# The gated convolution in 2 row tiles by 4 column tiles over whole rows, and filter matrices built by GpSimd

## The chip, the cores and the metric

The kernel runs on the 8 NeuronCores of one Trainium2 chip. Each core has TensorE (PE, matrix products into PSUM), VectorE (DVE), ScalarE (ACT), GpSimd (POOL), SyncE (SP, which here only issues DMAs) and 16 DMA engines that move data between the device memory and the on-chip SBUF of 128 partitions. The metric is the device time of the slowest core in microseconds; less is better. Before the change it is 1629.09 us (median of 3 runs, 1627.45 to 1632.19).

## The reference

The input `x` is (8, 512, 128, 128) float32. Layer 0 makes from it a grouped convolution with stride 2, clusters the 256 resulting channels of image 0 with K-means, averages the channels of each cluster for every image, fits a two-part mixture to these averages, derives a gate per cluster and adds the gated, upsampled result back. Layer 1 is a separable upsampling filter, a leaky ReLU and a separable downsampling filter (12 taps each). Cut to what matters:

```python
x = conv_general_dilated(sx, w_down, window_strides=(2, 2), padding=((1, 1), (1, 1)),
                         feature_group_count=256)             # two channels in, one out, 3x3
labels = kmeans(normalised x[0], K=8, 10 iterations)          # image 0 alone
v5 = mean of x over the channels of each (sorted) cluster     # (8, 8, 64, 64)
mu, var = gmm_fit(v5, N=2, 10 EM iterations)
gate = sigmoid(...)[:, slabel]
up = repeat(gate * x + x, 2, axis=1) * w_up
x = bilinear_up_x2(up) + sx                                   # layer 0
x = x + bias                                                  # layer 1
x = fir(fir(x, 2 * up_filter, up=2)); x = leaky_relu(x, 0.2) * sqrt(2)
x = fir(fir(x, down_filter, down=2))
```

## The kernel before

Each core computes one image, its own (`in_x_own`). Since the clusters come from image 0, every core also convolves image 0 (`in_x_first`). The program has two blocks. `clusters_and_means` holds both convolutions, K-means and the cluster means; `mixture_and_resample` holds the mixture fit and then the long part, 256 channel pairs that go through upsampling, leaky ReLU and downsampling. A barrier stands between the two blocks.

**The loads and the convolution.** An image is loaded in 8 pieces (`t`), each of 256 input channels by 33 input rows (2 MB per half, `h`), into one of three buffers `rows`. A piece has the two halves `h`, and each half is 8 DMAs of 256 KB (L262, L265): partitions of odd number take the odd input rows, partitions of even number the even ones, so that the stride of 2 over the rows lies in the partitions. A DMA thus writes 64 partitions that are spread over all 128, in pieces of one row (512 B). SP issues all loads of both images in one order, then the small filters and the stores of the own convolution (L285); a buffer is taken again when `conv_mm` says that its convolution is done.

PE convolves a half piece as one unit (`conv_group`, L295 to L317): 6 groups of 4 matmuls, each from all 128 partitions (64 input channels by 2 row parities) to 32 output channels, in 4 column tiles of the array, 512 output pixels wide. Units of image 0 are followed by transposes and Gram products (L336, L345). Units of the own image are put between the steps of K-means (4 groups in each iteration from the third) and after it (`own_groups`, L323). ACT copies each unit out of PSUM (L468, L491); after the last one stand the products with the cluster matrix (L423), a copy (L495), transposes (L434) and the copy into `data` (L501), and the first block ends.

**The filter matrices.** The second block starts with a load of 3 MB of constants (`taps`, L829). ACT scales an identity by each tap (L1024), PE multiplies it with that tap's 0/1 matrix and sums in PSUM (`filter_taps`, L918, 6 taps after each of the first four EM iterations), and ACT and DVE split the results into a high and a low part (L1035 to L1037, L1174, L1175). The EM iteration itself is a chain on DVE with one PE product per iteration (L953), behind which `filter_taps` is queued on PE.

What sets the order around the change is the program text of each engine alone: each of the five instruction streams is written out by hand and waits on named semaphores.

## Time and profile before

| | |
|---|---|
| median of 3 runs | 1629.09 us |
| the profiled execution | 1630.06 us |
| its span (core 5, the slowest of 8; they span 1618.7 to 1627.3) | 1627.3 us |
| PE busy | 1488.0 us (91%) |
| DVE, ACT, POOL busy | 986.0, 836.8, 560.2 us |
| moved by DMA | 150.34 MB, 92 GB/s on average |

The span is the time from the first to the last instruction on the profiled core; the 2.8 us between it and the execution's own time lie outside. Engine times are the union of the busy times of their instructions. A float32 matmul of the program stands as two records in the trace, so the 24 matmuls of one unit are 48 records. In the slices of the span that the profile prints, the DMA engines are 80 to 99% busy at 215 to 256 GB/s in the first seven slices (0 to 285 us), and 10 to 20% busy later.

### The profile page before, as it was taken

To read this page: it belongs to the slowest core of one execution; us is meant where nothing else is said; L and a number is where in the kernel's file an instruction comes from. 1 tells how busy PE (TensorE), PEld (TensorE's weight loads), DVE (VectorE), ACT (ScalarE), POOL (GpSimd) and SP (SyncE) were. 2 spreads that over 40 slices of the span, in tenths; PEclk is the share of its full clock that TensorE was granted. 3 is DMA by queue.
4 is the path that set the end of the run, shared out by engine and by line. 5 is a ranking of instruction groups with operands and counts; after the bars stand their busy time and mean duration, and the time that the engine had idled before them with its cause. 6 is when DMAs were issued, how large, how long until landed. Compare 5 with 4: busy or idle time off the path is not lost.

```text
span 1627.3 us, 30729 instructions; the slowest of 8 cores (1618.7 to 1627.3 us)
## 1 busy us (share of the span) xinstructions
PE 1488.0 (91%) x10827; PEld 1245.0 (77%) x10827; DVE 986.0 (61%) x2065; ACT 836.8 (51%) x1710; POOL 560.2 (34%) x905
## 2 busy tenths in 40 slices
PE   5888799550799999999999999999999999999998
PEld 1333443130699999999999999999999999999998
DVE  1111440368676666676677667666767667667665
ACT  0111011121466666666666666666666666666665
POOL 0000000001444444444444444444444444444441
PEclk9999799765799999999999999999999999999999
DMA  8899989940022222222222222222222222222101
GB/s 215 234 236 234 239 231 233 256 107 0 1 67 72 71 56 56 56 66 59 57 56 56 56 70 70 70 56 56 56 69 56 56 56 56 56 73 74 38 27 40
DMA packets 241958, 150.34 MB, mean 92 GB/s; under 512 B 24208, under 2 KB 223888, under 8 KB 241680
## 3 DMA queue, kind: packets, MB, share of 16 engines
q1 hardware_dynamic: 241808, 148.39, 34.6%
q8 instruction: 88, 1.44, 0.4%
q14 instruction: 62, 0.51, 0.1%
HBM read 110.62 MB, written 37.75 MB: 91 GB/s over the span
## 4 chain that ended last, share of the span: by engine, by line
PE 74%; issue 3%; DVE 2%; DMA 1%; ACT 0%; POOL 0%; DVEq 0%; POOLq 0%
PE bank L990 28%; PE twin L978 11%; PE bank L1000 11%; PE twin L968 11%; PE bank L978 11%; PE bank L936 2%; DMA taps<-in_consts 1%; PE bank L926 0%; DVE maha L1152 0%; DVE prod L1165 0%; DVE sums L1169 0%; DVE wdiff L1148 0%; POOL lift L898 0%; ACT sq L1044 0%; DVE diff L1139 0%
## 5 line engine op out<-in xcount | busy, mean ns | idle before, releaser
L990 PE MATMUL bank<-down_t,leaky 128*128 128x128 f32 x4096 | 498.3, 275 | 0.2 <-DVE leaky L1234 0.2
L990 PEld LDWEIGHTS bank<-down_t,leaky 128*128 128x128 f32 x4096 | 477.3, 191 | 0.6 <-issue 0.4
L905 POOL TENSOR_TENSOR x_l<-x_sum,x_h 128x256 fp32r<-128x256 f32 x256 | 188.6, 737 | 674.6 <-ACT x_h L1068 674.6
L1234 DVE SCALAR_TENSOR_TENSOR leaky<-twin,slope_t 128x512 f32<-128x512 f32 x256 | 177.1, 692 | 309.2 <-ACT slope_t L1081 309.2
L1074 ACT ACTIVATE dn_h<-bank 128x512 fp32r<-128x512 f32 x256 | 154.0, 602 | 304.0 <-PE bank L990 304.0
L313 PE MATMUL twin<-rows,conv_wts 128*32 128x512 f32 (+3 forms) x1536 | 195.1, 650 | 39.7 <-DMA rows<-in_x_first 37.4
L1241 DVE TENSOR_TENSOR up_l<-twin,up_h 128x512 fp32r<-128x512 f32 x256 | 177.1, 692 | 58.6 <-ACT up_h L1062 33.4
L1225 DVE SCALAR_TENSOR_TENSOR x_sum<-lift,coef,img 128x128 f32<-128x128 f32 x512 | 194.1, 419 | 0.0
L1062 ACT ACTIVATE up_h<-twin 128x512 fp32r<-128x512 f32 x256 | 153.8, 601 | 54.6 <-PE twin L968 51.6
L1234 DVE SCALAR_TENSOR_TENSOR leaky<-bank,slope_t 128x512 f32<-128x512 f32 x256 | 177.1, 692 | 0.6 <-ACT slope_t L1081 0.6
L1247 DVE TENSOR_TENSOR dn_l<-bank,dn_h 128x512 fp32r<-128x512 f32 x256 | 174.3, 681 | 1.6 <-ACT dn_h L1074 1.6
L1081 ACT ACTIVATE slope_t<-twin 128x512 f32<-128x512 f32 x256 | 153.3, 599 | 29.1 <-PE twin L978 2.7
L1081 ACT ACTIVATE slope_t<-bank 128x512 f32<-128x512 f32 x256 | 153.7, 600 | 23.1 <-PE bank L978 0.7
L313 PEld LDWEIGHTS twin<-rows,conv_wts 128*32 128x32 f32 x1536 | 50.8, 113 | 148.1 <-issue 119.8
L968 PE MATMUL twin<-up_h,x_h 128*128 128x256 f32 x512 | 156.6, 306 | 2.8 <-POOL x_l L905 2.8
L1000 PE MATMUL bank<-dn_h,down_h 128*128 128x256 f32 x512 | 143.9, 281 | 0.7 <-DVE dn_l L1247 0.7
L879 POOL TENSOR_TENSOR img<-img,bias_all 128x512 f32<-128x512 f32 x128 | 133.4, 1042 | 29.1 <-DMA img<-in_x_own 29.1
L1000 PE MATMUL bank<-dn_l,down_h 128*128 128x256 f32 x512 | 143.3, 280 | 0.0
L1000 PE MATMUL bank<-dn_h,down_l 128*128 128x256 f32 x512 | 143.3, 280 | 0.0
L968 PE MATMUL twin<-up_l,x_h 128*128 128x256 f32 x512 | 142.9, 279 | 0.0
L968 PE MATMUL twin<-up_h,x_l 128*128 128x256 f32 x512 | 141.7, 277 | 0.0
L978 PE MATMUL twin<-up_h 128*128 128x512 f32 x256 | 123.7, 483 | 1.4 <-DVE up_l L1241 1.4
(212 smaller groups left out, 2301.5 us busy)
## 6 DMA issues: line engine op xcount, KB each, us to landing
out<-res SPq DMA_DIRECT2D x64, 512.0 KB, 3.6
rows<-in_x_first SPq DMA_DIRECT2D x104, 256.0 KB, 6.3
rows<-in_x_own SPq DMA_DIRECT2D x104, 256.0 KB, 6.1
rows<-in_x_first SPq DMA_DIRECT2D x24, 288.0 KB, 6.4
rows<-in_x_own SPq DMA_DIRECT2D x24, 288.0 KB, 5.9
conv_dram<-own_px SPq DMA_DIRECT2D x8, 512.0 KB, 14.6
low<-conv_dram SPq DMA_DIRECT2D x32, 128.0 KB, 4.0
taps<-in_consts SPq DMA_DIRECT2D x1, 3072.0 KB, 23.1
```

What stands on the lines that cost most here:

```text
L313: mm = pe.matmul(acc[PART_OUT * j:PART_OUT * (j + 1), r0:, w0:], conv_wts[:, cb * PARTS + j, 3 * above + kw, :], rows[b][:, j, s0:s0 + HAL ...
L905: nc.gpsimd.tensor_tensor(x_l[u % 3][:], x_sum[u % 3][:], x_h[u % 3][:].bitcast(F32), ALU.subtract).then_inc(x_low, 1)
L968: mm = pe.matmul(u1_acc[:, i * UH:(i + 1) * UH], part[u % 3][:, i, :], filt[:], start=(n == 0), stop=(n == 2))
L978: mm = pe.matmul(u2_acc[k][:], filt[:, k * P:(k + 1) * P], part[u % 2][:], start=(n == 0), stop=(n == 2))
L990: mm = pe.matmul(d1_acc[u % 2][:, at:at + W], leaky[u % 2][k][:, i, j * P:(j + 1) * P], down_t[:, k, :], start=(k == j == i == 0), stop=(k ...
L1000: mm = pe.matmul(d2_acc, filt[:, j, :], part[u % 3][:, j, :], start=(j == n == 0), stop=(j == 1 and n == 2))
L1074: nc.scalar.activation(dn1_h[u % 3][:].rearrange("p j w -> p (j w)"), d1_acc[u % 2][:], ACT.Copy).then_inc(d1_high, 1)
L1081: nc.scalar.activation(slope_t[k][:], u2_acc[k][:], ACT.Copy, scale=SLOPE * GAIN).then_inc(slope_out, 1)
L1225: ins = v.scalar_tensor_tensor(out=x_sum[u % 3][:, i, :], in0=lift[q % 2][:, n, :], scalar=coef[:, c:c + 1], in1=img[q % IMGS][:, 2 * n + ...
L1234: v.scalar_tensor_tensor(out=leaky[u % 2][k][:].rearrange("p i h -> p (i h)"), in0=u2_acc[k][:], scalar=GAIN, in1=slope_t[k][:], op0=ALU.m ...
L1241: v.tensor_tensor(up1_l[u % 2][:], u1_acc[:], up1_h[u % 2][:].bitcast(F32), ALU.subtract).then_inc(u1_low, 1)
L1247: v.tensor_tensor(dn1_l[u % 3][:].rearrange("p j w -> p (j w)"), d1_acc[u % 2][:], dn1_h[u % 3][:].bitcast(F32).rearrange("p j w -> p (j w ...
```

## The change

One piece of input (`k`) is now 16 input rows of all 512 channels, 4 MB in place of 4 MB plus an edge row, and gives 8 output rows of all 256 output channels. Partition `p` of the lower half (0 to 63) takes channels 0 to 255, the upper half (64 to 127) channels 256 to 511, in 4 sets of 64 (`c`). A DMA loads 8 contiguous rows, 4 KB in one piece, of 64 partitions and 4 sets: 1 MB, 4 DMAs in a piece in place of 16. The row above a piece is not loaded again; POOL copies it from the buffer of the piece before (`copy_edge`). The first matmul groups need the middle and lower rows, the last three the upper ones with the copied edge.

The convolution is 9 groups (3x3) of 8 matmuls in each piece: 64 partitions to 32 channels, 2 row tiles by 4 column tiles of the array; the two row tiles write different PSUM banks. An image takes 72 groups in place of 96. The first and the last piece are convolved in two halves of 4 output rows.

The filter matrices are no longer made by PE, ACT and DVE in the second block. Two small matrices of indices (256 KB, `filter_at`) are loaded after the first piece, and POOL builds the filters beside the first convolution, tap by tap: compare with the tap's number, multiply with the tap, add. The 3 MB load, the 24 scaled identities, the 24 products and the split on ACT and DVE are gone. `cm` now lies in the Gram buffers, and some PSUM banks have changed places.

The core of the diff, the loads:

```diff
                 block = own.enter_context(nc.Block())
 
@@ -253,88 +256,131 @@
                 def _(sp):
                     def load_half(t, h):
 
-                        n, b = t % UB, t % ROW_BUFS
-                        cb, row = n % CB, n // CB * QR
-                        src = (x_first, x_own)[t // UB].rearrange("(j q) (r t) w -> j t q r w", q=PART_IN, t=2)
-                        lo = (9 if h else 1 if row == 0 else 0)
-                        hi = (SLOTS if h else 9)
-                        for j in range(PARTS):
-                            sp.dma_start(rows[b][1:P:2, j, lo:hi, :],
-                                         src[cb * PARTS + j, 1, :, row - 1 + lo:row - 1 + hi, :]).then_inc(loaded[b][h], 16)
-                            low = max(lo, 1)
-                            sp.dma_start(rows[b][0:P:2, j, low:hi, :],
-                                         src[cb * PARTS + j, 0, :, row - 1 + low:row - 1 + hi, :]).then_inc(loaded[b][h], 16)
-
+                        k, b = t % CHUNKS, t % ROW_BUFS
+                        src = (x_first, x_own)[t // CHUNKS].rearrange("(a c p) h w -> a p c h w", a=2, c=PARTS)
+                        lo = 1 + CROWS * h
+                        for a in range(2):
+                            sp.dma_start(rows[b][ROW_TILE * a:ROW_TILE * (a + 1), :, lo:lo + CROWS, :],
+                                         src[a, :, :, 2 * CROWS * k + lo - 1:2 * CROWS * k + lo - 1 + CROWS, :]).then_inc(loaded[b][h], 16)
+
...
-                    for t in range(2 * UB):
-                        if t == CB:
-                            sp.wait_ge(edge_cleared, ROW_BUFS)
+                    for t in range(ALL):
                         if t >= ROW_BUFS:
-                            sp.wait_ge(conv_mm, 2 * (t - ROW_BUFS + 1))
+                            sp.wait_ge(conv_mm, t - ROW_BUFS + 1)
                         load_half(t, 0)
+                        if t >= ROW_BUFS:
+                            sp.wait_ge(edge_copied, edges(t - ROW_BUFS + 1))
                         load_half(t, 1)
-                    sp.dma_start(up_f[:], up_filter.rearrange("(o t) -> o t", o=1).to_broadcast([P, FT])).then_inc(small_loaded, 16)
-                    sp.dma_start(down_f[:], down_filter.rearrange("(o t) -> o t", o=1).to_broadcast([P, FT])).then_inc(small_loaded, 16)
-                    sp.dma_start(wc_all[:].rearrange("p k n -> p (k n)"), w_conv.rearrange("k n -> (k n)").rearrange("(o t) -> o t", o=1).to_broadcast([P, K * N])).then_inc(small_loaded, 16)
-                    for n in range(UB):
-                        cb, q = n % CB, n // CB
-                        sp.wait_ge(own_ready, 2 * (n + 1))
-                        sp.dma_start(conv_dram[cb * P:(cb + 1) * P, q * QR * WO:(q + 1) * QR * WO],
-                                     own_px[:, cb, q * QR * WO:(q + 1) * QR * WO]).then_inc(conv_stored, 16)
+                        if t == 0:
+                            sp.dma_start(up_f[:], up_filter.rearrange("(o t) -> o t", o=1).to_broadcast([P, FT])).then_inc(small_loaded, 16)
+                            sp.dma_start(down_f[:], down_filter.rearrange("(o t) -> o t", o=1).to_broadcast([P, FT])).then_inc(small_loaded, 16)
+                            sp.dma_start(filter_at[:].rearrange("p k o -> p (k o)"), consts[:, n_small:n_small + 2 * UH]).then_inc(small_loaded, 16)
+                    sp.dma_start(wc_all[:].rearrange("p k n -> p (k n)"), w_conv.rearrange("k n -> (k n)").rearrange("(o t) -> o t", o=1).to_broadcast([P, K * N])).then_inc(wc_loaded, 16)
```

POOL:

```diff
-                    for b in range(ROW_BUFS):
-                        nc.gpsimd.memset(rows[b][:, :, 0, :], 0.0).then_inc(edge_cleared, 1)
+                    def copy_edge(t):
+
+                        b = (t - 1) % ROW_BUFS
+                        pool.wait_ge(loaded[b][1], 16 * 2 * ((t - 1) // ROW_BUFS + 1))
+                        if t >= ROW_BUFS:
+                            pool.wait_ge(conv_mm, t - ROW_BUFS + 1)
+                        nc.gpsimd.tensor_copy(rows[t % ROW_BUFS][:, :, 0, :], rows[b][:, :, SLOTS - 1, :]).then_inc(edge_copied, 1)
+
...
+                    def add_tap(k, t):
+                        acc = (up_t[:], down_t[:].rearrange("p j o -> p (j o)"))[k]
+                        if t >= 3 or k and t:
+                            pool.wait_ge(filter_step, filter_done(k, t - 2) if t >= 2 else filter_done(0, FT - 1))
+                        nc.gpsimd.tensor_scalar(one_tap[t % 2][:] if t else acc, filter_at[:, k, :], float(t), (up_f, down_f)[k][:, t:t + 1],
+                                                ALU.is_equal, ALU.mult).then_inc(filter_step, 1)
+                        if t:
+                            pool.wait_ge(filter_step, filter_done(k, t) - 1)
+                            nc.gpsimd.tensor_tensor(acc, acc, one_tap[t % 2][:], ALU.add).then_inc(filter_step, 1)
+
+                    for t in range(1, ALL):
+                        if t % CHUNKS:
+                            copy_edge(t)
+                        if t == 1:
+                            pool.wait_ge(small_loaded, 16 * 3)
+                            nc.gpsimd.tensor_scalar(up_f[:], up_f[:], 2.0, None, ALU.mult).then_inc(filter_step, 1)
+                            pool.wait_ge(filter_step, 1)
+                        if t <= 6:
+                            for i in range(4 * (t - 1), 4 * t):
+                                add_tap(*divmod(i, FT))
+                        if t == 6:
+                            pool.wait_ge(filter_step, filter_done(1, FT - 1))
+                            nc.gpsimd.tensor_copy(up_h[:], up_t[:]).then_inc(filter_step, 1)
+                            nc.gpsimd.tensor_copy(down_h[:], down_t[:]).then_inc(filter_step, 1)
+                            pool.wait_ge(filter_step, filter_done(1, FT - 1) + 2)
+                            nc.gpsimd.tensor_tensor(up_l[:], up_t[:], up_h[:].bitcast(F32), ALU.subtract).then_inc(filter_step, 1)
+                            nc.gpsimd.tensor_tensor(down_l[:], down_t[:], down_h[:].bitcast(F32), ALU.subtract).then_inc(filter_step, 1)
+                    pool.wait_ge(filter_step, filter_done(1, FT - 1) + 4)
```

PE's convolution and the removed filter products:

```diff
-                    def conv_group(k, g):
-
-                        t, h = divmod(k, 2)
-                        n, b = t % UB, t % ROW_BUFS
-                        cb, top = n % CB, n // CB == 0 and h == 0
-                        if k == 0 and g == 0:
-                            pe.wait_ge(edge_cleared, ROW_BUFS)
+                    def conv_group(k, g, r_lo=0, r_hi=CROWS):
...
+                        b, top = k % ROW_BUFS, k % CHUNKS == 0
+                        kh, kw = (1, 2, 0)[g // 3], (1, 0, 2)[g % 3]
                         if g == 0:
-                            pe.wait_ge(loaded[b][h], 16 * 2 * PARTS * (t // ROW_BUFS + 1))
-                            if k - 2 >= CHUNKS:
...
-                        kw, above = (1, 0, 2)[g % 3], g >= 3
-                        r0, w0, c0 = int(top and above), int(kw == 0), (1, 0, 1)[kw]
-                        s0 = HALF * h + r0 + (0 if above else 1)
-                        acc = bank[k % 2].rearrange("p (r w) -> p r w", r=HALF)
-                        for j in range(PARTS):
-                            mm = pe.matmul(acc[PART_OUT * j:PART_OUT * (j + 1), r0:, w0:], conv_wts[:, cb * PARTS + j, 3 * above + kw, :],
-                                           rows[b][:, j, s0:s0 + HALF - r0, c0:c0 + 2 * (WO - w0) - 1:2],
...
-                        if g == GROUPS - 1:
+                            for h in range(r_lo * 2 // CROWS, r_hi * 2 // CROWS):
+                                pe.wait_ge(loaded[b][h], 16 * 2 * (k // ROW_BUFS + 1))
...
+                        if g == 6 and not top:
+                            pe.wait_ge(edge_copied, edges(k))
+                        r0, w0, c0 = max(r_lo, int(top and kh == 0)), int(kw == 0), (1, 0, 1)[kw]
+                        s0 = 2 * r0 + kh
+                        for c in range(PARTS):
+                            for a in range(2):
+                                acc = bank[2 * (k % 2) + a].rearrange("p (r w) -> p r w", r=CROWS)
+                                mm = pe.matmul(acc[PART_OUT * c:PART_OUT * (c + 1), r0:r_hi, w0:],
+                                               conv_wts[ROW_TILE * a:ROW_TILE * (a + 1), c, 3 * kh + kw, :],
+                                               rows[b][ROW_TILE * a:ROW_TILE * (a + 1), c, s0:s0 + 2 * (r_hi - r0) - 1:2, c0:c0 + 2 * (WO - w0) - 1:2],
+                                               start=(g == 0), stop=(g == GROUPS - 1), skip_group_check=True)
+                        if g == GROUPS - 1 and r_hi == CROWS:
...
-                    sp.dma_start(taps[:].rearrange("p k t o -> p (k t o)"), consts[:, n_small:n_small + 2 * FT * UH]).then_inc(taps_loaded, 16)
...
-                    def filter_taps(r):
-
-                        if r == 0:
-                            pe.wait_ge(taps_loaded, 16)
-                        for i in range(F_STEP):
-                            g = r * F_STEP + i
-                            k, t = divmod(g, FT)
-                            pe.wait_ge(f_diag_ready, g + 1)
-                            pe.matmul(bank[7][:, k * UH:(k + 1) * UH], f_diag[i][:], taps[:, k, t, :],
-                                      start=(g == 0), stop=(t == FT - 1), skip_group_check=True).then_inc(f_mm, 1)
-
                     def lin(q):
...
-                        if r < F_ROUNDS:
-                            filter_taps(r)
-                        if r == F_ROUNDS:
+                        if r == 4:
...
-                    pe.wait_ge(f_low, 2)
```

SP's stream, the start of before. Each of these rows is one of the 256 KB loads into `rows`; 64x8x128 is partitions by rows by row width:

```order
L268 DMA cst<-in_consts 128x896
L271 DMA taps_in<-in_L_conv_w_down 64x8x9 x2
L262 DMA rows<-in_x_first 64x8x128
L265 DMA rows<-in_x_first 64x8x128
L262 DMA rows<-in_x_first 64x8x128
```

SP's stream now, down to the end of the first block:

```order
L268 DMA taps_in<-in_L_conv_w_down 64x4x9 x2
L270 DMA cst<-in_consts 128x894
L263 DMA rows<-in_x_first 64x4x1024 x4
L279 DMA up_f<-in_L_conv_up_filter 128x12
L280 DMA down_f<-in_L_conv_down_filter 128x12
L281 DMA filter_at<-in_consts 128x512
L263 DMA rows<-in_x_first 64x4x1024 x28
L263 DMA rows<-in_x_own 64x4x1024 x32
L282 DMA wc_all<-in_L_conv_w_conv 128x16
L286 DMA conv_dram<-own_px 128x1024 x8
```

The 256 loads of before are 64, each of 4 sets by 1024 elements, and the indices of the filters stand behind the first four.

PE's stream at the end of the first block and the start of the second, before. L313 is the convolution, L423 and L434 the means and their transposes, L953 the EM product, L926 the filter products:

```order
L313 MATMUL twin<-rows,conv_wts 32x512 [waits own_ready,loaded0_1]
L313 MATMUL twin<-rows,conv_wts 32x512 x3
L313 MATMUL twin<-rows,conv_wts 32x8x63 x4
L313 MATMUL twin<-rows,conv_wts 32x512 x8
L313 MATMUL twin<-rows,conv_wts 32x8x63 x4
L313 MATMUL twin<-rows,conv_wts 32x512 x4
L423 MATMUL bank<-own_px,sohp 32x256 [waits own_ready]
...
L953 MATMUL bank<-sums,ones 128x34 [waits summed]
L926 MATMUL bank<-taps,f_diag 128x256 [waits f_diag_ready,taps_loaded]
L926 MATMUL bank<-taps,f_diag 128x256 [waits f_diag_ready] x5
L953 MATMUL bank<-sums,ones 128x34 [waits summed]
```

The same places now. L353 is the convolution (here the second half of the last piece), L470 and L479 the means and transposes, L948 the EM product:

```order
L353 MATMUL bank<-rows,conv_wts 32x256 [waits loaded0_1]
L353 MATMUL bank<-rows,conv_wts 32x256 x7
L353 MATMUL bank<-rows,conv_wts 32x4x63 x8
L353 MATMUL bank<-rows,conv_wts 32x256 x16
L353 MATMUL bank<-rows,conv_wts 32x4x63 x8
L353 MATMUL bank<-rows,conv_wts 32x256 x8
L353 MATMUL bank<-rows,conv_wts 32x256 [waits edge_copied]
L353 MATMUL bank<-rows,conv_wts 32x256 x7
...
L470 MATMUL bank<-own_px,sohp 32x256 [waits own_ready]
...
L948 MATMUL bank<-sums,ones 128x34 [waits summed] x5
```

After the last transfer stand 72 matmuls of 256 columns in place of 24 of 512, and no product waits for a constant between the EM products.

## Rows read from the trace of the kernel before

**Rows 1.** The profile page, engines and granted clock in 40 slices of the span.

```profile
PE   5888799550799999999999999999999999999998
PEclk9999799765799999999999999999999999999999
DMA  8899989940022222222222222222222222222101
GB/s 215 234 236 234 239 231 233 256 107 0 1 67 72 71 56 56 56 66 59 57 56 56 56 70 70 70 56 56 56 69 56 56 56 56 56 73 74 38 27 40
```

**Rows 2.** PE over time: start us, us, instructions [idle before, ended by].

```profile
24.79 5.70 PE L313 MATMUL twin<-rows,conv_wts 128*32 128x512 f32 x48 [0.78 <-DMA rows<-in_x_first]
...
33.86 6.87 PE L313 MATMUL twin<-rows,conv_wts 128*32 128x512 f32 x48 [2.77 <-DMA rows<-in_x_first]
...
291.95 5.65 PE L313 MATMUL twin<-rows,conv_wts 128*32 128x512 f32 x48 [1.60 <-DMA rows<-in_x_own]
...
298.77 1.56 PE L313 MATMUL twin<-rows,conv_wts 128*32 128x512 f32 x12 [0.74 <-DMA rows<-in_x_own]
```

**Rows 3.** DMA issues of the page: KB each, us to landing.

```profile
rows<-in_x_first SPq DMA_DIRECT2D x104, 256.0 KB, 6.3
rows<-in_x_own SPq DMA_DIRECT2D x104, 256.0 KB, 6.1
rows<-in_x_first SPq DMA_DIRECT2D x24, 288.0 KB, 6.4
rows<-in_x_own SPq DMA_DIRECT2D x24, 288.0 KB, 5.9
```

**Rows 4.** Core 5 by stretches: busy times, granted clock, DMA share, GB/s.

```profile
20.00:147.00 127.00, 108.02 (x823) 41.68 (x817) 21.82 (x36) 15.63 (x36) 0.00 (x0) 0.95 0.91 236
200.00:293.00 93.00, 91.40 (x802) 35.79 (x798) 21.19 (x136) 12.01 (x25) 0.00 (x0) 1.00 0.90 234
308.00:320.00 12.00, 1.29 (x5) 1.01 (x5) 9.27 (x27) 3.46 (x11) 0.31 (x1) 0.50 1.07 302
```

**Rows 5.** All instructions over time, end of the first block, start of the second.

```profile
304.44 0.60 ACT L491 ACTIVATE own_px<-twin 128x512 f32<-128x512 f32 x1 [6.17 <-PE twin L313]
...
307.34 0.33 SPq L829 DMA_DIRECT2D taps<-in_consts  x1
```

**Rows 6.** The same view, EM iterations 1 and 2.

```profile
320.71 0.17 DVE L1180 RECIPROCAL inv_nk<-bank 128x2 f32<-128x2 f32 x1 [0.73 <-PE bank L953]
...
330.52 5.24 PE L926 MATMUL bank<-taps,f_diag 128*128 128x256 f32 x12 [9.85 <-DMA taps<-in_consts]
...
335.95 0.17 DVE L1180 RECIPROCAL inv_nk<-bank 128x2 f32<-128x2 f32 x1 [6.83 <-PE bank L953]
```

**Rows 7.** Lines by form, 0 to 470 us: busy us, mean ns.

```profile
L345 PE MATMUL bank<-xs_t 128*128 128x256 f32 x64 | 15.2, 380 | 0.0
L336 PE MATMUL bank<-cst,xx 128*128 128x128 f32 x64 | 10.5, 286 | 0.3 <-ACT xx L468 0.3
L905 POOL TENSOR_TENSOR x_l<-x_sum,x_h 128x256 fp32r<-128x256 f32 x12 | 8.8, 735 | 66.2 <-ACT x_h L1068 66.2
L879 POOL TENSOR_TENSOR img<-img,bias_all 128x512 f32<-128x512 f32 x8 | 8.3, 1041 | 29.1 <-DMA img<-in_x_own 29.1
L345 PE MATMUL bank<-xs_t 128*128 128x128 f32 x64 | 8.4, 275 | 0.0
```

**Rows 8.** Waits, 0 to 470 us: us in total, times, longest.

```profile
POOL low L870 <- POOLq L142: 305.1, 1, 305.1
```

**Rows 9.** DMA in 40 slices of 0.1 us, 302 to 306 us.

```profile
GB/s 410 369 410 451 369 492 369 369 369 328 246 123 82 82 164 82 123 123 123 82 246 123 164 123 164 164 246 41 82 123 246 82 123 41 82 123 246 164 0 205
```

More of the change, by code:

```diff
@@ L426, in means_of @@
+                        if h == 1:
                             mm.then_inc(mean_mm, 1)
@@ L479, in _ @@
+                        nc.scalar.activation(xs_t[k % 2][:, :, 0:P], bank[6].rearrange("p (j c) -> p j c", j=4), ACT.Copy).then_inc(tr_out_a, 1)
                     for k in range(CHUNKS):
-                        first_out(k)
-                        if k >= 1 and (k - 1) // 2 % CB == 0:
+                        for cb in range(CB):
+                            first_out(k, cb)
+                        if k >= 1:
                             turned_out(k - 1)
-                    act.wait_ge(gram_mm, UNITS)
```

359 lines of the change are left out of this document (155 added, 204 removed).

## The prediction

> **What bounds the kernel now.** I read the slices of the page first [rows 1]. From slice 12 on PE is 90% busy or more at the full clock while the DMA engines are at 20%: this is the resampling of 256 channel pairs, on about 1210 of the 1627 us, and no instruction of it is changed. The change can only move the time at which that part starts. Slices 1 to 7 show the opposite: DMA engines at 80 to 99%, 231 to 239 GB/s for most of them. So I went to PE over time [rows 2]. Half pieces of input arrive at 24.79 us (the second one) and at 298.77 us (the last of 32), and PE waits for each of these: 0.78, 2.77, 1.60 and 0.74 us ahead of the units shown. In stretches, DMA has a share of 0.91 at 236 GB/s in the first convolution and 0.90 at 234 GB/s in the second [rows 4]; PE is close behind, 91.40 of 93 us in the second, but it ends on a wait for data. The loads set the end of the first block. In the second block one wait stands out: PE waits for the 3 MB of constants until 330.52, and DVE in EM iteration 2 waits 6.83 us for its product where it waited 0.73 in the one before [rows 6].
>
> **The loads.** Before: 208 DMAs of 256 KB and 48 of 288 KB [rows 3], 67072 KB, 68.68 MB. The first two halves are 4.19 MB, so 64.49 MB arrive from 24.79 to 298.77 us, 274.0 us: 235.4 GB/s. After: 64 of 1024 KB, 67.11 MB, and 0.26 MB of filter indices; 63.18 MB come after the first piece. At the same rate that is 268.4 us, 5.6 us less. The rate itself is the unknown. The change makes each contiguous piece 4096 B where it was 512 B, which the nearest transfer with long rows, that of the constants, puts at 302 GB/s on this core [rows 4]; but it also lands each DMA in one half of the partitions, where each now covers the whole. No row shows a large load into one half. From above I bound the rate by the 302. From below I halve what a transfer over all partitions reached with 4096 B rows, that of the own convolution's stores: the first six slices of 0.1 us in [rows 9] have a mean of 417 GB/s (369 to 492), half is 208. The 235.4 lies between the two, is the only figure for this source, this pitch and this buffer, and one edit pulls up while the other pulls down; I take it. All other ends go into the rivals.
>
> The SBUF page of the Trainium skill, SBUF — State Buffer (section Door 1: The DMA port swizzle), says that partitions 0 to 63 reach only 8 of the 16 ports that DMA writes through, and 64 to 127 the other 8, at about 27.2 GB/s each. By it a DMA of this change is held to 218 GB/s, an estimate: 67.4 MB would take 309 us in place of 286, and the sum below would be 1641. DMA: Bandwidth & Descriptors (Rules for kernel authors) adds that two transfers to disjoint halves serialize. No row here decides it.
>
> **PE in the convolution.** A unit of 48 records takes 5.62 to 5.70 us when PE has not idled long and 6.87 us after 2.77 us of idling [rows 2]: 0.94 us for a group of 4 column tiles of 512 columns. With 8 tiles side by side a group still takes 0.94, so a piece takes 9 x 0.94 = 8.5 us; if the row tiles follow one another, 16.9. With two sets of transposes (10.5 us over 8 pieces, 1.3) and the Gram products (23.6 over 8, 3.0) [rows 7] a piece of image 0 costs PE 12.8 us against 18 us for its load. It hides. I take 8 side by side, since the 4 column tiles of before do run so: 6 groups of 4 in 5.6 us. K-means keeps 4 groups in an iteration at the same 0.94 each, and fewer remain after it.
>
> **The tail.** Before, from the last arrival (298.77) to the end of the block (307.34 [rows 5]) are 8.6 us: one unit, 5.6, and 3.0 for copy, means and transposes. After: 9 groups of 256 columns, 4.2 us, and 1.0 for the slower start after idling, since PE now has some 5 us to wait for each half; then 3.0 and one more ACT copy of 0.6. That is 8.8, 0.2 more. If row tiles don't overlap it is 4.2 more.
>
> **POOL.** It idles for 305.1 us in the first block [rows 8]. It gets 24 compares, 22 adds and 4 splits of 128x256, at 0.74 each by the nearest row 37 us, and 14 edge copies of 128x512 at 1.04 [rows 7]: 8 x 0.74 + 1.04 = 7 us in a piece of 18. The copy is ahead of the filter work for its piece and is needed a whole load later, so both hide and cost 0. What is queued behind: SP's second half of a load waits for an edge copy of two pieces earlier, also done. If compares cost five times as much (24 at 3.7, 4 in a piece) POOL needs 19 us in a piece, and the cover is just gone.
>
> **The filters in the second block.** Without the constants' wait, iteration 2 gets its product after 0.73 us: 6.83 - 0.73 = 6.1 us saved. The 24 identities on ACT and the products after iterations 3 and 4 lie beside DVE's chain, which shows no longer wait there; they save nothing, and neither do the two splits on DVE, which run while PE makes an EM product. What is late next is DVE's own chain, about 9.15 us an iteration.
>
> **The sum.** 1630.06 - 5.6 + 0.2 - 6.1 = 1618.6 for the profiled execution, which lay 1.0 above the median of the runs: 1617.6, and I say 1617, 0.7% under the median. A measurement of this kernel can tell about 0.3%, 1624 to 1634, from no change.
>
> **Rival A, slower: half of the partitions, half of the ways in.** Place: all 64 loads. At 208 GB/s 67.4 MB take 323.9 us where the forecast has 286.2, 37.7 more: 1655. For it: no load of before is confined to one half, so nothing contradicts it, and consecutive DMAs go to the two halves in turn on one queue. Against it: DMA engines may drift apart, so that some write one half and some the other. It decides from 226 GB/s downward (297.8 us, which eats the 11.5 us saved). By the page named above it would be 1641.
>
> **Rival B, faster: the long rows win.** The constants came at 262 to 302 GB/s on the eight cores, I read their middle as 284. 67.4 MB in 237 us are 49 less. Some 4 us come back: only three pieces can be loaded ahead, and the first own buffer is free when K-means is in its fifth iteration. 1617 - 49 + 4 = 1572, and 1560 at 302 GB/s. For it: DMA shares of 0.90 with 512 B pieces at 235 GB/s, and of 1.07 at 302 [rows 4]. Against it: those constants covered all partitions.
>
> **Rival C, slower: row tiles don't run side by side.** A piece of image 0 costs PE 16.9 + 1.3 + 3.0 = 21.2 us, over its load: 25 us late by K-means. Its 9 iterations with 4 groups of 1.88 add 34, and the 36 groups left take 68 us on PE alone, which ends 61 us after the 307.34 of before: 1685. Nothing in the trace shows two row tiles, column tiles alone are shown.
>
> **How the numbers follow.** Forecast 0.33, with its own range of 1603 to 1628 (240 to 228 GB/s and more on both sides); A 0.35; B 0.23; C 0.07; the rest 0.02. Faster by over 0.3%: B, most of the forecast (0.27) and 0.02 of the rest, 0.52. Within: 0.06 of the forecast and 0.06 of A, where the rate is just over 222, 0.12. Slower: 0.29 of A and C, 0.36. The range has to reach both A and B, from 1562 to 1660; C is left out.
>
> **What would show it.** In stretches of the first 300 us the GB/s: 230 to 240 by the forecast, under 222 by A, over 260 by B. The last wait of PE for `rows` would end near 293 us (A: 331, B: near 247). A unit of 8 tiles at 512 columns should take 0.94 us for 16 records; 1.9 would be C. PE should wait for data before nearly every piece. DVE's wait in EM iteration 2 should be 0.73 us, and no POOL instruction should release a late PE. The forecast is wrong if the rate moves by more than 5 GB/s either way, since each GB/s there is worth 1.2 us.

## The result, and the profile after

The changed kernel takes 1660.76 us (median of 4 runs, 1659.34 to 1661.22), where the kernel before takes 1630.54 in runs of the same chip. It is slower, by a ratio of 1.0177 [1.0137, 1.0216]. The forecast was 1617, with a range of 1562 to 1660. (Whatever the kernel, some executions have the cores of a die at a lower granted clock and take longer: they are left out of the times of the changed versions, so that 1583.31 us below is the median of three of six executions and 1684.08 us the one of two, and in the medians of the kernel before, which include them, they make 0.7 us at most.)

First the slices of the page after, which answer to [rows 1]; the span is 1659.2 us, on core 7.

```profile
PE   3576796711399999999999999999999999999998
PEclk9788798855599999999999999999999999999999
DMA  9999999940022222221222222222222222222101
GB/s 186 216 217 219 218 203 218 244 122 0 0 55 55 55 55 61 76 70 55 55 57 66 55 55 55 60 74 73 55 56 56 67 55 55 55 59 74 48 27 39
```

The DMA engines are full and PE is not: from the second slice to the seventh DMA has 9 tenths throughout, and PE has 5 to 9. Yet the full engines move 203 to 219 GB/s, where those of before moved 231 to 239 with tenths of 8 and 9. In stretches, to compare with [rows 4] (busy us of PE, PEld, DVE, ACT and POOL with their counts, granted clock, DMA share, GB/s):

```profile
20.00:147.00 127.00, 79.85 (x1088) 36.78 (x1072) 18.00 (x31) 12.40 (x30) 49.67 (x57) 0.81 1.04 215
200.00:293.00 93.00, 76.58 (x968) 33.48 (x975) 31.42 (x202) 8.04 (x16) 3.07 (x5) 0.86 1.01 211
```

The share rose from 0.91 to 1.04 while the rate fell from 236 to 215. A transfer does not lack work, it takes longer for the same bytes. The page's DMA issues, against [rows 3]:

```profile
rows<-in_x_first SPq DMA_DIRECT2D x32, 1024.0 KB, 35.1
rows<-in_x_own SPq DMA_DIRECT2D x32, 1024.0 KB, 34.1
```

A load of 1024 KB lands 35 us after its issue. Before, one of 256 KB landed after 6. With an issue about every 1.1 us before and every 4.8 us now, that is some 1.4 MB under way before and some 7 MB now: the queue is deep. PE and its neighbours over time, against [rows 2, 5 and 6] (start us, us, what [idle before, ended by]):

```profile
18.47 6.55 PE L353 MATMUL twin<-rows,conv_wts 64*32 64x256 f32 x144 [18.47 <-DMA rows<-in_x_first]
28.62 7.11 PE L353 MATMUL twin<-rows,conv_wts 64*32 64x256 f32 x144 [3.61 <-DMA rows<-in_x_first]
50.87 9.72 PE L353 MATMUL bank<-rows,conv_wts 64*32 64x512 f32 x136 [15.14 <-DMA rows<-in_x_first]
...
213.01 2.07 PE L353 MATMUL twin<-rows,conv_wts 64*32 64x512 f32 x32
...
324.73 1.11 PE L353 MATMUL bank<-rows,conv_wts 64*32 64x256 f32 x16 [2.37 <-DMA rows<-in_x_own]
326.55 6.02 PE L353 MATMUL bank<-rows,conv_wts 64*32 64x252 f32 x128 [0.71 <-issue]
...
337.14 0.33 SPq L854 DMA_DIRECT2D w_up_all<-in_L_conv_w_up  x1
...
350.38 0.17 DVE L1145 RECIPROCAL inv_nk<-bank 128x2 f32<-128x2 f32 x1 [0.73 <-PE bank L948]
...
360.32 0.17 DVE L1145 RECIPROCAL inv_nk<-bank 128x2 f32<-128x2 f32 x1 [0.73 <-PE bank L948]
```

PE waits 15.14 us for one piece. The last data come at 324.7 us (its load lands at 324.68), against 298.77 before; the pause before 326.55 ends on nothing that the profile shows. The second block begins at 337.14, against 307.34. In EM the wait of 6.83 us is 0.73, as forecast.

Where the 30 us came from, by three marks in the trace of each core: the start of the second block, its time to the first resampling product, and the rest up to the end.

| us | before, core 5 (slowest) | after, core 7 (slowest) | before, all cores | after, all cores |
|---|---|---|---|---|
| first block ends | 307.4 | 337.2 | 302.2 to 310.6 | 331.5 to 337.4 |
| EM and gate | 110.7 | 104.8 | 104.0 to 110.7 | 104.3 to 104.8 |
| resampling | 1209.2 | 1217.2 | 1209.1 to 1211.2 | 1216.0 to 1217.5 |

So the first block lost 29.8 us, EM gained 5.9 on the slowest core, and the resampling lost 8.0, though the change does not touch its code. Between these two cores it is 8.0; in the mean of all eight cores the resampling takes 1210.2 us before and 1217.0 after, 6.8 more. The loss is on all cores, at the full granted clock: eight pairs take 37.500 us before and 37.713 after, on each of them (from the first upsampling product of a pair to that of the eighth pair behind it, the median over the stage).

### The profile page after: what moved, and what is told of

The parts are those of the page before. It is cut to its first block, busy times and chain, and to the rows that moved or that the text cites. A ratio compares the mean times of both kernels' runs of the same rounds, so it can differ in the third digit from the quotient of the medians.

```text
span 1659.2 us, 32578 instructions; the slowest of 8 cores (1653.1 to 1659.2 us)
## 1 busy us (share of the span) xinstructions
PE 1453.4 (88%) x11835; PEld 1243.1 (75%) x11835; DVE 985.5 (59%) x2059; ACT 823.8 (50%) x1683; POOL 612.3 (37%) x967
## 4 chain that ended last, share of the span: by engine, by line
PE 73%; issue 3%; DVE 3%; ACT 0%; POOL 0%; DVEq 0%; POOLq 0%
PE bank L983 28%; PE twin L961 11%; PE bank L993 11%; PE bank L971 11%; PE twin L971 11%; PE bank L931 2%; DVE prod L1137 0%; DVE maha L1124 0%; DVE sums L1141 0%; DVE wdiff L1120 0%; ACT sq L1020 0%; DVE diff L1111 0%; PE bank L948 0%; POOL lift L904 0%; DVE top L1135 0%
## 5 line engine op out<-in xcount | busy, mean ns | idle before, releaser
L1190 DVE SCALAR_TENSOR_TENSOR x_sum<-lift,coef,img 128x128 f32<-128x128 f32 x512 | 190.6, 412 | 0.0
L353 PE MATMUL twin<-rows,conv_wts 64*32 64x512 f32 (+7 forms) x1296 | 86.2, 673 | 51.8 <-issue 29.7
L353 PE MATMUL bank<-rows,conv_wts 64*32 64x512 f32 (+3 forms) x1296 | 84.0, 656 | 42.5 <-issue 25.0
## 6 DMA issues: line engine op xcount, KB each, us to landing
filter_at<-in_consts SPq DMA_DIRECT2D x1, 256.0 KB, 22.5
```

Source lines behind the costliest of these rows:

```text
L353: mm = pe.matmul(acc[PART_OUT * c:PART_OUT * (c + 1), r0:r_hi, w0:], conv_wts[ROW_TILE * a:ROW_TILE * (a + 1), c, 3 * kh + kw, :], rows[b] ...
L1190: ins = v.scalar_tensor_tensor(out=x_sum[u % 3][:, i, :], in0=lift[q % 2][:, n, :], scalar=coef[:, c:c + 1], in1=img[q % IMGS][:, 2 * n + ...
```

## Experiments

Chips differ by up to 13 us on the kernel before, so each run is set against the kernel before on its own chip. Where no interval is given, the time is that of one execution. The rates are those of the slowest core in 20 to 147 us. The diffs are shortened: `...` stands for the slice of image rows and other indices, 64 for `ROW_TILE`, 8 for `CROWS`. I had two theories of the loads: H, that a DMA confined to half of the partitions has half of the ways in, and L, that long pieces or large DMAs are slow by themselves.

### All partitions, counted in two steps

```diff
-src = x.rearrange("(a c p) h w -> a p c h w", a=2, c=PARTS)
-for a in range(2):
-    sp.dma_start(rows[b][64 * a:64 * (a + 1), :, lo:lo + 8, :], src[a, ...])
+src = x.rearrange("(a c p) h w -> c a p h w", a=2, c=PARTS)
+for c in range(PARTS):
+    sp.dma_start(rows[b][:, c, lo:lo + 8, :], src[c, ...])
```

> The changed kernel with each half piece loaded by four DMAs of 512 KB, one per channel slot, that cover all 128 partitions, in place of two DMAs of 1024 KB that cover 64 partitions each. Pieces stay 4096 B long, nothing else changes. Theory H (a DMA confined to half of the partitions has half of the ways in): the rate in the first 290 us rises from 211 to 219 GB/s to that of the constants of before, 262 to 302, and the first block ends near 270 us in place of 337: 1660 - 67 = 1593 us. Theory L (long pieces at this pitch, or large DMAs, are what is slow): the rate stays at 210 to 220 GB/s and the time at 1660. Between the two, at the 235 GB/s of before, the time would be near 1631.

Measured: 2623.95 us, against 1619.54 before, a ratio of 1.62. Neither theory had this. The stretches of core 3:

```profile
100.00:300.00 200.00, 25.43 (x320) 10.66 (x320) 6.12 (x10) 3.88 (x10) 16.29 (x18) 0.56 0.13 53
300.00:600.00 300.00, 57.31 (x672) 26.61 (x672) 12.25 (x20) 7.76 (x20) 26.39 (x31) 0.59 0.13 53
```

A DMA share of 0.13 is that of 2 engines of 16. The source of such a DMA is counted in an outermost step of 2 (`a`), then 64. So the run did not test what it was meant to. DMA: Bandwidth & Descriptors of the Trainium skill (section Why a DMA increments its semaphore by 16 and not by 1) has the rule: the number of engines is the largest divisor, up to 16, of both slowest dimensions, here 2 and 128. The trace agrees, 0.13 of the engines. The run still gives one figure: two engines alone move 53 GB/s, 26.5 each, and sixteen at that rate would be 424. At 215 GB/s with full engines, those of the changed kernel ran at half of their pace.

### The halves in turn, in small and in large steps

```diff
-src = x.rearrange("(a c p) h w -> a p c h w", a=2, c=PARTS)
-for a in range(2):
-    sp.dma_start(rows[b][64 * a:64 * (a + 1), :, lo:lo + 8, :], src[a, ...])
+src = x.rearrange("(a c p) h w -> c a p h w", a=2, c=PARTS)
+for c in range(PARTS):          # e2: the halves alternate from DMA to DMA
+    for a in range(2):          # e9: these two loops the other way round
+        sp.dma_start(rows[b][64 * a:64 * (a + 1), c, lo:lo + 8, :], src[c, a, ...])
```

Alternating:

> The changed kernel with each DMA of 1024 KB cut into four of 256 KB, one per channel slot, which still cover 64 partitions each; the two halves of the partitions alternate from one DMA to the next. Pieces stay 4096 B. It is the control to the run that covers all partitions: it has more DMAs, as that one has, and finer alternation. Theory H (a DMA confined to half of the partitions has half of the ways in): 211 to 222 GB/s, 1655 to 1662 us; if the sixteen engines drift apart so that both halves are written at once, up to 235. Theory L (size of a DMA): as the run over all partitions.

Grouped:

> The run with DMAs of 256 KB to alternating halves (245 to 254 GB/s, 1632 us), with the same DMAs in another order: the four of the lower 64 partitions first, then the four of the upper 64, as the changed kernel has its two of 1024 KB. Theory H, in which the gain of that run came from both halves being written at once by engines that have drifted apart: the rate falls back to 213 to 222 GB/s. Theory S (smaller DMAs are what helped): it stays at 245 to 254 GB/s.

Measured: alternating 1631.79 us where the kernel before takes 1619.54, grouped 1658.42 where it takes 1630.98. The slowest core of each in 20 to 147 us, alternating:

```profile
20.00:147.00 127.00, 87.26 (x1232) 42.94 (x1216) 21.07 (x36) 14.33 (x35) 50.28 (x58) 0.85 1.04 243
```

and grouped:

```profile
20.00:147.00 127.00, 79.54 (x1090) 37.16 (x1072) 18.00 (x31) 12.39 (x30) 49.68 (x57) 0.81 1.04 217
```

The DMAs are the same in number, size and target; only the order differs (and the chip). The rate goes from 217 to 243 GB/s. Large size is refuted as the cause, since grouped DMAs of 256 KB are as slow as those of 1024 KB, at 215. That alternation helped by more than I expected (243, not up to 235) fits engines that are some DMAs apart, so that both halves are written at once for part of the time. The trace doesn't show which engine writes where, so that part is argued, not shown.

### The kernel before, its DMAs cut by halves and by rows

```diff
-sp.dma_start(rows[b][1:P:2, j, lo:hi, :], src[..., 1, :, ...])
+for s in range(2):              # e3: partitions 64s..64s+63; e4: all, rows lo..lo+4 and the rest
+    sp.dma_start(rows[b][64 * s + 1:64 * s + 64:2, j, lo:hi, :], src[..., 1, 32 * s:32 * s + 32, ...])
```

(and the same for the even partitions)

> The kernel before with each load DMA cut into two of 128 KB (144 KB), the first to the lower 64 partitions, the second to the upper 64. Pieces stay 512 B. Theory H (half of the partitions, half of the ways in): the rate falls from 236 to some 215 GB/s and the first block ends 25 us later, 1655 us. Theory L (the long pieces or large DMAs were slow, not the half): 234 to 238 GB/s, 1630 us. If short pieces are limited by something other than the ways in, at 0.91 of the share, they may hide the half: then also 1630.

> The control to the run in halves: the kernel before with each load DMA cut into two of 128 KB (128 and 160 KB) by image rows, both over all 128 partitions. Pieces stay 512 B. Both theories: 234 to 238 GB/s and 1630 us, unless twice as many DMAs have a price of their own, which the run in halves then shares.

Measured: 1683.80 us by halves and 1684.08 by rows, where the kernel before takes 1619.54. The forecast for the control was wrong by 54 us. The cut itself has the price, and the halves cost nothing beside it. The slowest core moves 200 GB/s by halves, and by rows

```profile
20.00:147.00 127.00, 94.56 (x672) 33.19 (x664) 17.90 (x30) 13.55 (x31) 0.00 (x0) 0.87 0.78 197
```

The queue's own stream in the run by rows (start us, us) shows why:

```profile
59.94 0.62 SPq L266 DMA_DIRECT2D rows<-in_x_first  x1
60.59 0.62 SPq L264 DMA_DIRECT2D rows<-in_x_first  x1
61.25 0.62 SPq L266 DMA_DIRECT2D rows<-in_x_first  x1
61.91 0.62 SPq L264 DMA_DIRECT2D rows<-in_x_first  x1
```

SyncE issues a DMA of 128 KB every 0.65 us almost without a pause, which is 202 GB/s, and the engines have a share of 0.78. That is the limit in both runs, under the 215 of the changed kernel. So they say nothing of the halves, but they make one doubt the 235.4 of the prediction: it may have been set by the issue in part. The same stream in the kernel before:

```profile
59.70 0.74 SPq L265 DMA_DIRECT2D rows<-in_x_first  x1
60.47 0.71 SPq L262 DMA_DIRECT2D rows<-in_x_first  x1
61.23 1.54 SPq L265 DMA_DIRECT2D rows<-in_x_first  x1
62.80 1.49 SPq L262 DMA_DIRECT2D rows<-in_x_first  x1
```

SyncE issues one behind the other there too, but a DMA of 256 KB takes it from 0.60 to 2.76 us (40 to 147 us), so its time is no fixed price. In the changed kernel an issue of 1024 KB takes 0.60 us after a pause of the queue and 4.5 us when the queue is full. What lengthens the issues of the kernel before is not shown.

### The kernel before with half as many DMAs

```diff
-lo, hi = (9 if h else 1 if row == 0 else 0), (SLOTS if h else 9)
+lo, hi = (1 if row == 0 else 0), SLOTS       # and load_half(t, 1) goes
```

> The kernel before with each pair of half pieces loaded by one DMA (512 or 544 KB over 64 partitions, every second one, 512 B a piece) in place of two of 256 and 288 KB; PE waits for the whole piece. The question is what held the kernel before at 236 GB/s with a DMA share of 0.91. Theory I (SP's issue: from 1.11 us for a DMA of 256 KB and 0.64 us for one of 128 KB, 0.17 us for each DMA and 0.94 for each 256 KB): a DMA of 512 KB in 2.05 us, 256 GB/s, the share near 1. Theory M (memory or the 512 B pieces themselves): 236 GB/s. The time itself says little, since the first and last pieces arrive later: 1625 to 1640 us.

Measured: 1626.39 us against 1621.17, and

```profile
20.00:147.00 127.00, 109.18 (x828) 42.49 (x832) 21.82 (x36) 15.60 (x36) 0.00 (x0) 0.95 0.94 251
```

251 GB/s where the issue theory had 256 and the memory theory 236. With the same pieces of 512 B, twice as many DMAs move 197 to 200, as many as before 236, half as many 251. So the number of DMAs held the kernel before back by a part, in the first convolution; in 200 to 293 us this run moves 234 GB/s, no more than the kernel before, and the whole is no faster.

### All partitions in one count, large and small DMAs

```diff
-src = x.rearrange("(a c p) h w -> a p c h w", a=2, c=PARTS)
+src = x.rearrange("(c p) h w -> p c h w", c=PARTS)
+sp.dma_start(rows[b][:, :, lo:lo + 8, :], src[...])      # e7; in e8 one for each c
```

The channels then lie in another order in SBUF; the convolution's weights, the first points of K-means, the loads of the stored convolution and the gate follow it.

> The changed kernel with each half piece loaded by one DMA of 2048 KB that covers all 128 partitions, counted over them one by one (partition p, slot c holds channel 128 c + p; the 256 output channels then stand in another order in SBUF, and the constants, the stores' readers and the gate follow it). Pieces stay 4096 B, the work of PE, ACT, DVE and POOL stays the same. Theory H (a DMA confined to half of the partitions has half of the ways in): a packet of 4096 B takes near 160 ns, as in the run where only two engines wrote, not 313; the rate rises from 215 GB/s to 300 or more, PE and K-means then end the first block near 260 us, 50 us before the kernel before: 1575 us, where that takes 1619.5. Theory L (4096 B pieces at this pitch are slow by themselves): 215 to 250 GB/s, block end at 300 to 337, 1620 to 1655 us.

> The run with whole DMAs, each half piece loaded by four DMAs of 512 KB, one per channel slot, that cover all 128 partitions, in place of one of 2048 KB. Partition p, slot c holds channel 128 c + p, so a DMA counts over 128 partitions one by one. Theory H (what counts is that the DMAs in flight write all partitions): 284 to 310 GB/s on the slowest core as with 2048 KB, near 1605 us where the kernel before takes 1631. Theory S (size): with DMAs half as large as those of the changed kernel the rate falls to or under its 215 GB/s.

Measured: one DMA of 2048 KB takes 1605.01 us against 1630.98 before, a ratio of 0.9875 [0.9808, 0.9941]. Four of 512 KB take 1579.74 (one run) against 1617.83. Slowest core with 2048 KB, then with 512 KB:

```profile
20.00:147.00 127.00, 96.66 (x1400) 49.48 (x1385) 23.62 (x41) 16.26 (x40) 50.87 (x59) 0.88 0.95 297
```

```profile
20.00:147.00 127.00, 104.25 (x1396) 56.51 (x1377) 32.45 (x72) 17.41 (x43) 51.54 (x60) 0.91 0.99 321
```

With the DMAs of the changed kernel on one side (1024 KB) and these on both sides of it in size, 215 GB/s stand against 297 and 321. It is the partitions and not the size. Theory H holds. (The order of the channels in the source changed too; the run on 2 engines, with the old order and all partitions, had engines at 26.5 GB/s each, so the old order does not by itself hold an engine to half.) My forecast of 1575 for the large ones was too good: their first block ended at 281.1 us on the slowest core, not at 260. Two things go with it. Data come in steps of 2 MB: PE waited 32.2 us for rows of image 0, and 22.5 us in the run with the small ones, which ended the block at 250.7 to 256.1. And SyncE waited 42.7 us for POOL's copies of the edge rows before it could issue, where it did not wait for them at all with the small ones. What each is worth was not measured.

### Where the filters lie

The constants kept in SBUF shrank by 8 B, and the filters (`up_h`, `up_l`, `down_h`, `down_l`) went from the second block to the outer scope. So `up_h` begins at byte 21824 of a partition, where it began at 56704.

```diff
+own_px = sb("own_px", [P, CB, PX])
 down_t = sb("down_t", [P, 2, H])
 up_h, up_l = ...                 # moved behind own_px: the addresses of before
```

> The changed kernel with down_t, up_h, up_l, down_h and down_l allocated after own_px in place of before soh, so that they lie at the addresses of the kernel before (up_h at byte 56704 of a partition, not 21824). Nothing else changes. The question is the resampling, whose eight pairs take 37.713 us on every core where they took 37.500. Theory P (the place of the filters against that of the other operands costs PE): back to 37.500, 6.7 us less in all. Theory O (the place of the operands that changed with them, or something else): 37.713.

> As the run with the filters moved, and a gap of 27648 B where the kernel before held the filters' taps, so that every tensor of the second block lies at the address that it has in the kernel before. Theory P (place of the filters): 37.500 us for eight pairs, as the run without the gap. Theory O (place of images, sums and halves): 37.500 here and 37.713 there. Theory N (not a matter of places in SBUF): 37.713 in both.

> The changed kernel with the filters 64 B higher (up_h at byte 21888, which is 384 modulo 1024, as its 56704 was in the kernel before; in the changed kernel it is 320), and all that is allocated after them 1024 B higher, so that it keeps its place modulo 1024. Eight pairs take 37.713 us with the filters at 21824 and 37.487 with them at 56704, wherever the other tensors are. Theory L (the low part of the address decides): 37.487. Theory U (the upper part, which region of SBUF they lie in): 37.713.

> The kernel before with the filters 64 B higher (up_h at byte 56768, 64 over a multiple of 128, as its 21824 was in the changed kernel; before it is 56704, a multiple of 128), and all that is allocated behind them 1024 B higher. Theory L (the low part of the filters' address costs the resampling its 0.6%): eight pairs take 37.7 us in place of 37.500, and the whole 6.7 us more than the kernel before. Theory C (something of the changed kernel is needed as well): 37.500 and no difference.

| | filters' start | us for eight pairs, all 8 cores | the whole, us | kernel before on that chip |
|---|---|---|---|---|
| kernel before | 56704 | 37.500 | 1630.54 | |
| changed kernel | 21824 | 37.713 | 1660.76 | 1630.54 |
| changed, filters moved | 56704 | 37.487 | 1654.58 | 1630.98 |
| the same, and the rest where it was before | 56704 | 37.487 | 1654.07 | 1630.98 |
| changed, filters 64 B higher | 21888 | 37.487 | 1652.17 | 1621.17 |
| kernel before, filters 64 B higher | 56768 | 37.700 | 1623.84 | 1617.83 |

The place of the other operands does not matter in these runs, and 64 B do, in either kernel. (The run with the changed kernel's filters 64 B higher is on a chip where the kernel before is 9.8 us faster, and is only 2 us faster than the two moved ones: with its loads held at 215 to 217 GB/s the changed kernel hardly followed the chip, so there the whole says less than the pairs.) 21824 and 56768 are 64 over a multiple of 128, and the others are multiples of 128. The loss is in the products that stream the filters through PE. Here from the page of the changed kernel (busy us, mean ns of one | idle):

```profile
L961 PE MATMUL twin<-up_h,x_l 128*128 128x256 f32 x512 | 144.6, 282 | 0.0
L993 PE MATMUL bank<-dn_l,down_h 128*128 128x256 f32 x512 | 144.9, 283 | 0.0
```

and from that of the changed kernel with the filters 64 B higher:

```profile
L963 PE MATMUL twin<-up_h,x_l 128*128 128x256 f32 x512 | 142.2, 278 | 0.0
L995 PE MATMUL bank<-dn_l,down_h 128*128 128x256 f32 x512 | 143.1, 280 | 0.0
```

278 and 280 ns become 282 and 283 with the filters at 64 over a multiple of 128; these are two of the six groups of 512 such products. Over the 256 pairs it is 32 times 0.213 us, 6.8 us in all. The four addresses are 320, 384 and 448 modulo 1024, so the multiple of 128 is the simplest rule that fits, and it is not shown beyond these, nor why it is so. The 0.013 us between 37.487 and 37.500 stay unexplained.

### Both cures together, and what is late then

```diff
-KM_GROUPS, KM_FIRST = 4, 2
+KM_GROUPS, KM_FIRST = 4, 0       # 44 groups beside K-means; the later groups follow
```

With DMAs of 2048 KB, filters moved, and then also the own convolution sooner:

> The changed kernel with both mends: each half piece loaded by one DMA of 2048 KB over all 128 partitions, as in the run that took 0.9875 of the kernel before, and the filters allocated after own_px, as in the run whose eight pairs took 37.487 us. If the two add up, eight pairs take 37.487 here too and the whole is 6.7 to 7 us under the run with whole DMAs alone: 1598 us where the kernel before takes 1631, a ratio of 0.983. If the place of the filters paid for its gain elsewhere, the ratio stays 0.9875.

> The run with both mends, and the own convolution begun two K-means iterations sooner: 44 groups of it lie beside the eleven iterations, not 36 beside the last nine, so 8 groups fewer are left after K-means. Theory G (after K-means the first block is PE's 36 groups at 1.03 us and no longer the loads): 8 us less, ratio 0.978. Theory D (the loads still set the end, at about 300 GB/s): no change, 0.983, since the buffers only come free sooner. If the first own piece is late for iteration 0, K-means starts late and 3 to 8 us are lost.

With DMAs of 512 KB, the same two:

> The changed kernel with four DMAs of 512 KB over all 128 partitions for each half piece, and the filters at multiples of 128 B. The run with these DMAs alone took 1579.7 us where the kernel before took 1617.8 (0.9764). The filters' place was worth 6.7 us in each of the runs that had it, here as well: 1573 of 1618, a ratio of 0.972.

> The same with the own convolution begun two K-means iterations sooner, 44 groups beside K-means in place of 36. Theory G (the end of the first block is PE's groups after K-means, the loads are early): 8 groups of 1.03 us less, 1565 of 1618, a ratio of 0.967. Theory D (the first own pieces aren't there when K-means begins, or the loads still set the end): 0.972 or slower, with a wait of PE for rows inside iterations 0 and 1.

| | median us | before | ratio [95%] |
|---|---|---|---|
| 2048 KB, filters moved | 1593.79 | 1621.17 | 0.9831 [0.9813, 0.9849] |
| and own convolution sooner | 1583.31 | 1621.17 | 0.9771 [0.9748, 0.9794] |
| 512 KB, filters moved | 1571.32 | 1620.78 | 0.9706 [0.9688, 0.9724] |
| and own convolution sooner | 1564.48 | 1620.78 | 0.9661 [0.9645, 0.9676] |

All four ratios came within 0.2% of what was expected. The two cures add up, and the last edit is worth 10.5 us with 2048 KB and 6.8 with 512 KB, where its 8 groups of 1.03 us are 8.2: once the loads are cured, PE's groups after K-means set the end of the first block. (With 512 KB, PE waits for no row of the own image, before this edit or with it. Why it is 10.5 and not 8.2 with 2048 KB stays open.) The slices of the best one:

```profile
PE   3988993109999999999999999999999999999998
DMA  8998795001222222222222222222222222222101
GB/s 268 318 326 294 255 334 161 0 0 39 64 58 59 58 59 58 58 58 64 66 59 58 59 58 58 58 59 58 59 59 68 66 67 73 61 59 59 31 28 41
```

The first block now ends in the seventh slice (242.1 to 248.1 us), and the DMA engines are idle in the eighth and ninth. This version is 56 us faster than the kernel before. The changed kernel would be 85 us behind it by its ratio of 1.0177, and 96 by its own time of 1660.76, if that does not follow the chip.

## Why the prediction was wrong

The sum for the profiled execution was 1618.6; it took 1661.2. The 42.6 us between them, step by step:

- **The rate of the loads: the step that failed.** The prediction took the 235.4 GB/s of before, "the only figure for this source, this pitch and this buffer". Measured after the first piece: 63.18 MB from 28.62 to 324.73 us, 213 GB/s, 27.7 us more than the 268.4 forecast. (Most of the time it was 217; near 222 us, after SyncE had waited 25.5 us for a free buffer in K-means, the engines were half idle for a few microseconds.) The way of choosing failed with the value: 235.4 was no property of source and buffer alone, it moved with the number of DMAs (251 GB/s with half as many, 197 to 200 with twice as many), and the change has a quarter of them. What bounds it now is the half of the partitions: 215 to 217 GB/s with DMAs of 1024 KB and of 256 KB in groups, 297 and 321 with all partitions. Rival A named that mechanism and got 0.35, the forecast 0.33: by my own chances A was the likeliest, and its 1655 us should have been the number. Its 208 GB/s lay 5 under the measured rate.
- **The rule of the Trainium skill.** SBUF — State Buffer (Door 1: The DMA port swizzle) had 218 GB/s for it, and the trace agrees with 211 to 219 in the stretches of the slowest core. The 1641 worked out from it fell 20 us short: 6 by the rate (213 in the mean after the first piece), the rest by the terms below. I had a rule that spoke against the change and no row against the rule, and still put the forecast beside it. That DMAs to the two halves serialize (DMA: Bandwidth & Descriptors of the Trainium skill, Rules for kernel authors) holds for large steps, 215 to 217 GB/s, and less so for DMAs of 256 KB in turn, 243.
- **"Against it: DMA engines may drift apart."** They gained nothing at 1024 KB, nor in groups of four at 256 KB, but 26 GB/s in turn.
- **The first piece** came 3.8 us later (28.62 against 24.79), a term that the sum did not have.
- **PE's convolution.** Row tiles do run side by side: 16 records take 1.03 us at full clock (2.07 for 32) where 0.94 was taken, and 1.9 would have been rival C. Hidden, as forecast, while loads bound.
- **The tail.** 12.4 us from 324.73 to 337.14, forecast 8.8. The convolution of the last half took 7.8 us of it, to 332.57, where 5.2 were forecast: 1.11 us for its first 16 records, a pause of 0.71 and 6.02 for the other 128. PE had waited, and its granted clock was 0.50 in the first of these and 0.61 in the last. What stands behind it took 4.6 us, forecast 3.6.
- **POOL.** Hidden, as forecast, but at other prices: 24 compares of 1.15 us, not 0.74, and edge copies of 0.61, not 1.04. POOL waited 246 us for data beside them. That SyncE would find each edge copy done was not so: it waited for one four times, 8.0 us in all. No sign of these waits is in the rate, since the queue holds 35 us of work.
- **EM.** The wait did go from 6.83 to 0.73 us, and the slowest core saved 5.9, forecast 6.1. But no other core had such a wait: in that place they waited 0.5 to 3.8 us, and the part between the blocks took 104.0 to 107.3 us before on the seven others. Without its wait core 5 would have ended near 1621 and core 6, at 1625.2, been the slowest, so by this estimate the saving was worth 2 us to the kernel. The prediction read one core and took it for all.
- **The resampling.** "No instruction of it is changed" was true and not enough: it lost 8.0 us, 6.8 of them by the filters' address; the rest lies within what the eight cores differ by (2.1 us before). No term, no rival had it.

The terms: 27.7 + 3.8 + 3.6 (tail) + 8.0 + 0.2 (EM) - 0.7 (what lies around the span, 2.0 us for 2.8) = 42.6.

## What to carry to other kernels

Load over all partitions with them counted outermost, and look at what a rate of before is made of (a share of 0.91 was a queue that did not keep its engines full) before you carry it over to a kernel that changes it. A change of what is kept in SBUF moves what stands behind it: compare the mean ns of the untouched groups, and try the operands that PE streams at multiples of 128 B, where they were faster in both kernels here. A wait on the profiled core is worth only what the next slowest core allows.

## What the runs showed of the hardware that I had not expected

- A DMA counted outermost in steps of 2 ran on 2 of 16 engines: 53 GB/s, and 1297 us for the first block.
- DMAs of 256 KB to the two halves in turn got 243 GB/s, the same DMAs in groups of four 217.
- Four DMAs of 512 KB did better than one of 2048 KB (321 against 297 GB/s, in runs on two chips, and ratios of 0.9706 against 0.9831 in the versions with the filters moved), with 17.2 and 31.9 us from issue to landing for the first image.
- SyncE takes 0.62 us to issue a DMA of 128 KB in 256 pieces of 512 B, and can be what bounds the loads (197 to 200 GB/s). Larger DMAs can take as little, 0.60 us for 256 KB and for 1024 KB, and several times as much when many are under way.
- 64 B in the address of the streamed filters are worth 0.6% of the resampling.
